# Attention and expert mixture on one core: GpSimd's row scatters placed between its weight subtractions

## The chip, the cores and the metric

The kernel runs on one core of a Trainium2 chip. The metric is device time in microseconds (us), median of several runs. Lower is better.

## What is computed

One layer of attention, then one mixture of experts, each behind a layer norm without gain and with a residual, on x of 8 x 512 tokens with 128 channels. Cut to what matters:

```python
x = x + attention(layernorm(x))            # 16 heads, rotary, causal
xf = layernorm(x).reshape(-1, 128)         # 4096 tokens
shared = gelu(xf @ w1s) * (xf @ w2s) @ w3s # hidden 512
idx = argmax(xf @ Wg, axis=-1)             # 8 experts, one for each token
for e in range(8):
    y = gelu(xf @ W1[e]) * (xf @ W2[e]) @ W3[e]
    final = final + where(idx == e, y, 0)
x = x + (shared + final)
```

## The kernel before

All engines are programmed by hand: each has its own list of instructions, run in order, and semaphores tie the lists together. Products in float32 precision are made of three matmuls of a high part and a low part of each operand. `attention` runs first (to about 760 us of the profile) and is not touched. `mixture` has three stages.

1. Routing. VectorE (DVE) makes from the logits the slot of each token in a list sorted by expert (`slot_u`). The semaphore `slotted` tells that it is ready.
2. The shared expert, in eight steps b, one for each batch of 512 tokens. These steps are called frames here. A frame has four chunks of 128 hidden units. For a chunk, TensorE (PE) makes the two hidden products (`ps_h`, six matmuls), ScalarE (ACT) the gelu (L1292), DVE the product `hid` (printed `acts`, L1437), ACT its high part `ht_hi` (L1297), DVE its low part `ht_lo` (L1441), and PE adds to `ps_y` (three matmuls). In each frame but the last ACT also makes the high part of the next batch's input (`fxt_hi`) and DVE the low part (`fxt_lo`, L1374); `sr` counts the batches that DVE has added into `x_res` (L1446). `fxt_lo` and `ht_lo` are the two DVE instructions of this stage with both inputs in SBUF; the others take one from PSUM. Beside this, the weights of the eight routed experts are split, one expert in each frame: SyncE (SP) loads them into one half of `w_raw` (even experts half 0, odd experts half 1), ACT makes the high part (L1303, semaphore `whi`), and GpSimd (POOL) the low part `we_lo` in six subtractions of 256 columns (L1241, semaphore `wlo`). POOL also writes the 4096 normed rows to `routed` in DRAM, at their slots, in 32 scatters of 128 rows (L1235, semaphore `spread`), four for each expert, ahead of that expert's subtractions.
3. The routed experts: 39 tiles of 128 rows, each loaded from `routed`, put through its expert on PE, ACT and DVE, and scattered to the output. It begins when PE has seen `wlo` of all eight experts, the last `sr`, and its first rows. SP loads these after the last scatter has landed.

The order on SP's queue matters twice: in frame b it waits for `wlo` of that expert before it loads the expert after the next into the same half of `w_raw`, with loads of `xt_raw` behind it, and at the end it waits for `spread` before the first rows.

```python
sp.wait_ge(wlo, b + 1)
sp.dma_start(w_raw[:, v, :], ...).then_inc(in_w[v], 16)
```

```python
pe.wait_ge(owned, 1)
pe.wait_ge(wlo, E)
pe.wait_ge(sr, BATCH + 2)
```

Of the kernel before, what the change touches and what calls it, by code (L numbers as in the profile page):

```python
# [6 lines left out]
F32 = mybir.dt.float32  # L7
# [5 lines left out]
ALU = mybir.AluOpType  # L13
# [9 lines left out]
QT = SEQ // P  # L23
# [1047 lines left out]
def mixture(nc, ctx, x_res, xn2, logits, xt2_all, routed, base, w_shared, w_experts, consts, out):  # L1071

    def sb(name, shape, dt):
        return ctx.enter_context(nc.sbuf_tensor(name, shape, dt))

    def sem(name):
        return ctx.enter_context(nc.semaphore(name))

    E, T = EXPERTS, TILES
    WALL = 3 * INTER  # L1080
    PIECE = INTER // 2
    ws_hi = sb("ws_hi", [P, WALL], F32R)
    ws_lo = sb("ws_lo", [P, WALL], F32R)
    w_raw = sb("w_raw", [P, 2, WALL], F32)
    we = sb("we", [P, 2, E, WALL], F32R)
    we_hi, we_lo = we[:, 0, :, :], we[:, 1, :, :]
# [13 lines left out]
    slot_u = sb("slot_u", [P, T], U32)  # L1100
# [30 lines left out]
    wlo = sem("wlo")  # L1131
# [5 lines left out]
    spread = sem("spread")  # L1137
# [91 lines left out]
    @block.gpsimd  # L1229
    def _(pool):  # L1230
        nc.gpsimd.memset(yt[:, 1, :], 0.0).then_inc(zero, 1)
        pool.wait_ge(slotted, 2)
        for b in range(BATCH):
            for t in range(QT * b, QT * (b + 1)):
                nc.gpsimd.indirect_dma_start(  # L1235
                    out=routed, out_offset=bass.IndirectOffsetOnAxis(ap=slot_u[:, t:t + 1], axis=0),
                    in_=xn2[:, QT + t, :], in_offset=None).then_inc(spread, 16)
            pool.wait_ge(whi, b + 1)
            for first in range(0, WALL, PIECE):
                part = slice(first, first + PIECE)  # L1240
                ins = nc.gpsimd.tensor_tensor(we_lo[:, b, part], w_raw[:, b % 2, part], we_hi[:, b, part].bitcast(F32), ALU.subtract)  # L1241
            ins.then_inc(wlo, 1)

        bound = pool.to_reg(TOKENS - 1)

        def gather(k, v):

            pool.wait_ge(rin[v], 16 * k + 16)
            nc.gpsimd.indirect_dma_start(
                out=res[:, v, :], out_offset=None, in_=base,  # L1250
                in_offset=bass.IndirectOffsetOnAxis(ap=rows[:, v, EMB:ROW].bitcast(U32), axis=0),
                bounds_check=bound, oob_is_err=False).then_inc(gin[v], 16)

        def scatter(k, v):
            pool.wait_ge(ra, RING * k + v + 3)
            nc.gpsimd.indirect_dma_start(  # L1256
                out=out, out_offset=bass.IndirectOffsetOnAxis(ap=rows[:, v, EMB:ROW].bitcast(U32), axis=0),
                in_=res[:, v, :], in_offset=None, bounds_check=bound, oob_is_err=False).then_inc(outd[v], 16)

        pool.wait_ge(sr, BATCH + 2)  # L1260
        nc.gpsimd.memset(res[:, :, :], 0.0).then_inc(zero, 1)
        pool.wait_ge(zero, 2)
        pool.wait_ge(based, 16 * BATCH)
        for v in range(AHEAD):
            gather(0, v)

        def turn(k, last):
            for v in range(LAST if last else RING):
                if v + AHEAD < (LAST if last else RING):
                    gather(k, v + AHEAD)  # L1270
                elif not last:
                    gather(k + 1, v + AHEAD - RING)
                scatter(k, v)

        for k in range(TURNS):
            turn(k, k == TURNS - 1)
# [440 lines left out]
```

## Time and profile before

| | us |
|---|---|
| time, median of 3 runs (1017.33 to 1018.2) | 1017.72 |
| the profiled execution's own time | 1017.63 |
| its span in the profile | 1015.8 |
| PE busy | 894.7 (88%) |
| DVE busy | 792.3 (78%) |
| ACT busy | 762.2 (75%) |
| POOL busy | 770.4 (76%) |

The profile is of one execution. Its time stands 1.83 us above its span. Busy shares are averages over stages with different limits, so they don't tell which engine a stage waits for. The stage of the change lies between 776.9 us, when POOL's first scatter starts, and 881.94 us, when PE starts on the first routed tile.

### The profile page before, as it was taken

The page shows a single profiled execution, that of the slowest core. Times are in us where ns is not written, and L with a number is a line of the kernel's source. Part 1 is how long each engine was busy: PE and PEld are TensorE (multiplying, and loading weights), DVE is VectorE, ACT ScalarE, POOL GpSimd, SP SyncE. Part 2 cuts the span into 40 slices and gives each one's busy share as a digit, 9 for nine tenths or more (in the row PEclk, how much of TensorE's full clock was granted, in tenths as well). Part 3 has the DMA queues.
Part 4 walks back from the last instruction along what each step waited for, and adds up shares of the span by engine and source line. Part 5 has one row for each costly group of instructions (what it writes and reads, how often), then busy time and mean ns, then how long its engine had stood idle before and what let it go on. Part 6 is the DMA issues. An engine that isn't in the chain of part 4 may idle for free. (4 is left out here: it accounts for less than half of the span.)

```text
span 1015.8 us, 26057 instructions
## 1 busy us (share of the span) xinstructions
PE 894.7 (88%) x8765; PEld 669.6 (66%) x8765; DVE 792.3 (78%) x2120; ACT 762.2 (75%) x1997; POOL 770.4 (76%) x513
## 2 busy tenths in 40 slices
PE   3499999999999999999999999999955888599995
PEld 1376777666677776767676677776634666388884
DVE  4888888888888888888898888888756777466663
ACT  3499989989998999998998999998823555244442
POOL 3599889979988988998898899889103677456664
PEclk9599999999999999999999999999986899799998
DMA  7472333322243332234323233432303443212220
GB/s 263 98 130 64 96 87 79 92 68 65 68 107 88 75 84 64 66 78 106 88 65 84 64 81 82 104 72 64 85 28 128 125 125 114 61 46 62 68 62 7
DMA packets 71842, 86.18 MB, mean 85 GB/s; under 512 B 13184, under 2 KB 57222, under 8 KB 71456
## 3 DMA queue, kind: packets, MB, share of 16 engines
q1 hardware_dynamic: 68192, 78.19, 30.6%
q0 software_dynamic: 3520, 6.32, 2.1%
q8 instruction: 74, 1.21, 0.5%
q14 instruction: 56, 0.46, 0.2%
HBM read 20.98 MB, written 11.70 MB: 32 GB/s over the span
## 5 line engine op out<-in xcount | busy, mean ns | idle before, releaser
L509 ACT ACTIVATE probs<-masked,negmax 128x128 f32<-128x128 f32 (+3 forms) x512 | 290.5, 574 | 61.9 <-DVE negmax L684 59.4
L684 DVE CUSTOM_DVE_ANT_0 masked<-ps_s,causal,exp_down 128x128 f32<-128x128 f32 (+3 forms) x512 | 269.4, 545 | 46.1 <-PE ps_s L933 41.1
L692 DVE TENSOR_TENSOR pt_lo<-ps_pt,pt_hi 128x384 f16<-128x384 f32 (+1 forms) x384 | 230.2, 600 | 59.0 <-ACT pt_hi L518 55.0
L942 PE MATMUL ps_pt<-ident,probs 128*128 128x128 f32 x1280 | 218.1, 285 | 5.0 <-ACT probs L509 3.1
L933 PE MATMUL ps_s<-stack 128*128 128x128 f16 (+3 forms) x1024 | 203.1, 301 | 10.9 <-DVE wo_lo L810 10.5
L956 PEld LDWEIGHTS ps_o<-v_parts,pt_hi 128*128 128x128 f16 x2560 | 146.8, 98 | 85.6 <-DVE pt_lo L692 28.0
L518 ACT CAST pt_hi<-ps_pt 128x384 f16<-128x384 f32 (+1 forms) x384 | 198.1, 516 | 0.9 <-PE ps_pt L942 0.9
L390 POOL TENSOR_TENSOR rot<-prod 128x1024 f32<-128x1024 f32 x62 | 147.3, 2376 | 55.2 <-issue 52.8
L956 PE MATMUL ps_o<-v_parts,pt_hi 128*128 128x64 f16 x2560 | 163.9, 193 | 10.6 <-DVE pt_lo L692 10.6
L375 POOL TENSOR_TENSOR prod<-k_half,rope 128x1024 f32<-128x1024 f32 x64 | 150.8, 2378 | 17.4 <-ACT k_half L482 17.4
L956 PE MATMUL ps_o<-v_parts,pt_lo 128*128 128x64 f16 x1280 | 152.4, 193 | 0.0
L942 PEld LDWEIGHTS ps_pt<-ident,probs 128*128 128x128 f32 x1280 | 134.1, 141 | 11.5 <-ACT probs L509 10.8
L956 PEld LDWEIGHTS ps_o<-v_parts,pt_lo 128*128 128x128 f16 x1280 | 115.9, 98 | 0.0
L509 ACT ACTIVATION_READ_ACCUMULATOR probs<-masked,negmax 128x1 f32 x512 | 105.7, 206 | 0.0
L933 PEld LDWEIGHTS ps_s<-stack 128*128 128x128 f16 x1024 | 89.7, 98 | 16.3 <-issue 10.6
L382 POOL TENSOR_TENSOR prod<-qa_half,rope 128x1024 f32<-128x1024 f32 x30 | 71.0, 2367 | 5.8 <-ACT qa_half L488 5.8
L405 POOL TENSOR_TENSOR halves<-rot,halves 128x1024 f16<-128x1024 f32 x31 | 66.8, 2156 | 2.5
L401 POOL CAST halves<-rot 128x1024 f16<-128x1024 f32 x62 | 65.1, 1050 | 4.0
L410 POOL TENSOR_TENSOR halves<-rot,halves 128x1024 f16<-128x1024 f32 x31 | 66.2, 2134 | 2.5
L1256 POOL DMA_INDIRECT out_dram<-res,rows x39 | 39.7, 1018 | 32.3 <-DVE res L1488 32.3
L1339 ACT ACTIVATE acts<-ps_h 128x512 f32<-128x512 f32 x39 | 23.3, 598 | 49.6 <-PE ps_h L1518 47.4
L1477 DVE TENSOR_TENSOR acts<-ps_h,acts 128x512 f32<-128x512 f32 x39 | 27.0, 692 | 40.9 <-ACT acts L1339 40.9
(193 smaller groups left out, 2035.7 us busy)
## 6 DMA issues: line engine op xcount, KB each, us to landing
stack<-halves SPq DMA_DIRECT2D x512, 96.0 KB, 2.2
w_raw<-w_experts_dram SPq DMA_DIRECT2D x8, 768.0 KB, 4.8
routed<-zero_row SPq DMA_DIRECT2D x1, 2515.5 KB, 18.2
rows<-routed SPq DMA_DIRECT2D x39, 64.5 KB, 1.8
xn<-xn_t SPq DMA_DIRECT2D x9, 256.0 KB, 2.7
xt_all<-xt SPq DMA_DIRECT2D x9, 256.0 KB, 2.7
rope<-rope_dram SPq DMA_DIRECT2D x1, 2048.0 KB, 10.2
xt_raw<-xt_all SPq DMA_DIRECT2D x8, 256.0 KB, 3.7
```

The lines of the kernel that those rows point to most:

```text
L375: nc.gpsimd.tensor_tensor(prod[:, 0, ab, :, :], k_half[:, ab:ab + 1, :].broadcast_to([P, 2, SEQ]), rope[:, 0, ab, :, :], ALU.mult).then_in ...
L382: nc.gpsimd.tensor_tensor(prod[:, 1, 0, :, :], qa_half[:, :].unsqueeze(1).broadcast_to([P, 2, SEQ]), rope[:, 1, 0, :, :], ALU.mult).then_i ...
L390: nc.gpsimd.tensor_tensor(rot[:, kq, :, :], prod[:, kq, 0, :, :], prod[:, kq, 1, :, :], ALU.add).then_inc(radd, 1)
L405: nc.gpsimd.tensor_tensor(halves[G % 2][:, :, 3, :], rot[:, 0, :, :], halves[G % 2][:, :, 0, :], ALU.subtract).then_inc(rlo, 1)
L410: nc.gpsimd.tensor_tensor(halves[G % 2][:, :, 2, :], rot[:, 1, :, :], halves[G % 2][:, :, 1, :], ALU.subtract).then_inc(rlo, 1)
L509: last = nc.scalar.activation(probs[u][:, cols], masked[u][:, cols], ACT.Exp, bias=negmax[:, par, i, h:h + 1], scale=-1.0, accum_out=rowsu ...
L518: nc.scalar.copy(pt_hi[u][:, :, :].rearrange("p k q -> p (k q)"), ps_pt[:, j % 2, 0:len(UNITS[u]) * P]).then_inc(pthi, 1)
L684: last = nc.vector.tensor_tensor_reduce(out=masked[u][:, cols], in0=ps_s[:, j % 2, cols], in1=causal[:, SEQ - P * (i + 1):], scale=exp_dow ...
L692: nc.vector.tensor_tensor(pt_lo[u][:, :, :].rearrange("p k q -> p (k q)"), ps_pt[:, j % 2, 0:len(UNITS[u]) * P], pt_hi[u][:, :, :].rearran ...
L933: last = nc.tensor.matmul(ps_s[:, j % 2, cols], st[:, part, q0:q0 + P], st[:, 0, 0:w], start=(part == 1), stop=(part == 2))
L942: last = nc.tensor.transpose(ps_pt[:, j % 2, k * P:(k + 1) * P], probs[u][:, k * P:(k + 1) * P], ident[:, :])
L956: last = nc.tensor.matmul(out, pt[:, blk, :], v_parts[:, par, v, k, h * DHEAD:(h + 1) * DHEAD], start=(k == 0 and pt is pt_hi[u] and v == ...
```

## The change

POOL issues the same 32 scatters and the same 48 subtractions in another order. Before, an expert's four scatters came in a row and then its six subtractions in a row. Now the expert's first scatter comes first, then subtractions 0 and 1, a scatter, subtraction 2, a scatter, subtractions 3 and 4, a scatter, and subtraction 5, which signals `wlo`. The wait for `whi` stands ahead of subtraction 0, so only one scatter of an expert is now ahead of that wait.

```diff
         for b in range(BATCH):
-            for t in range(QT * b, QT * (b + 1)):
-                nc.gpsimd.indirect_dma_start(
-                    out=routed, out_offset=bass.IndirectOffsetOnAxis(ap=slot_u[:, t:t + 1], axis=0),
-                    in_=xn2[:, QT + t, :], in_offset=None).then_inc(spread, 16)
+            spread_tile(QT * b)
             pool.wait_ge(whi, b + 1)
-            for first in range(0, WALL, PIECE):
-                part = slice(first, first + PIECE)
-                ins = nc.gpsimd.tensor_tensor(we_lo[:, b, part], w_raw[:, b % 2, part], we_hi[:, b, part].bitcast(F32), ALU.subtract)
-            ins.then_inc(wlo, 1)
+            w_low(b, 0)
+            w_low(b, 1)
+            spread_tile(QT * b + 1)
+            w_low(b, 2)
+            spread_tile(QT * b + 2)
+            w_low(b, 3)
+            w_low(b, 4)
+            spread_tile(QT * b + 3)
+            w_low(b, 5).then_inc(wlo, 1)
```

`spread_tile(t)` is the scatter of tile t and `w_low(e, piece)` the subtraction of one piece, both with the operands that they had. The lists of PE, DVE, ACT and SP stay as they were.

POOL at the start of the shared stage, the first two experts, before (`DMA routed` is a scatter, `TENSOR_TENSOR we` a subtraction):

```order
L1231 MEMSET res 128x512
L1235 DMA routed<-xn,slot_u 4992x129 [waits slotted]
L1235 DMA routed<-xn,slot_u 4992x129 x3
L1241 TENSOR_TENSOR we<-w_raw,we 128x256 [waits whi]
L1241 TENSOR_TENSOR we<-w_raw,we 128x256 x5
L1235 DMA routed<-xn,slot_u 4992x129 x4
L1241 TENSOR_TENSOR we<-w_raw,we 128x256 [waits whi]
L1241 TENSOR_TENSOR we<-w_raw,we 128x256 x5
```

The same place in the changed kernel, the first expert and the start of the second:

```order
L1231 MEMSET res 128x512
L1235 DMA routed<-xn,slot_u 4992x129 [waits slotted]
L1241 TENSOR_TENSOR we<-w_raw,we 128x256 [waits whi]
L1241 TENSOR_TENSOR we<-w_raw,we 128x256
L1235 DMA routed<-xn,slot_u 4992x129
L1241 TENSOR_TENSOR we<-w_raw,we 128x256
L1235 DMA routed<-xn,slot_u 4992x129
L1241 TENSOR_TENSOR we<-w_raw,we 128x256 x2
L1235 DMA routed<-xn,slot_u 4992x129
L1241 TENSOR_TENSOR we<-w_raw,we 128x256
L1235 DMA routed<-xn,slot_u 4992x129
L1241 TENSOR_TENSOR we<-w_raw,we 128x256 [waits whi]
```

Three of an expert's scatters have moved behind its wait for `whi`, and no more than two subtractions stand in a row.

POOL at the end of the stage, the last expert and the first instruction of the next stage, before:

```order
L1235 DMA routed<-xn,slot_u 4992x129 x4
L1241 TENSOR_TENSOR we<-w_raw,we 128x256 [waits whi]
L1241 TENSOR_TENSOR we<-w_raw,we 128x256 x5
L1261 MEMSET res 128x1024 [waits sr]
L1249 DMA res<-base,rows 128x128 [waits rin0,based,zero]
```

The same place in the changed kernel (its lines from here on are 12 higher):

```order
L1235 DMA routed<-xn,slot_u 4992x129
L1241 TENSOR_TENSOR we<-w_raw,we 128x256 [waits whi]
L1241 TENSOR_TENSOR we<-w_raw,we 128x256
L1235 DMA routed<-xn,slot_u 4992x129
L1241 TENSOR_TENSOR we<-w_raw,we 128x256
L1235 DMA routed<-xn,slot_u 4992x129
L1241 TENSOR_TENSOR we<-w_raw,we 128x256 x2
L1235 DMA routed<-xn,slot_u 4992x129
L1241 TENSOR_TENSOR we<-w_raw,we 128x256
L1273 MEMSET res 128x1024 [waits sr]
L1261 DMA res<-base,rows 128x128 [waits rin0,based,zero]
```

The last scatter, for which SP waits before it loads the first rows, now has only one subtraction behind it, where it had six.

## Rows read from the trace of the kernel before

**Rows 1.** The page: span, and the chain that ended last, by engine.

```profile
span 1015.8 us, 26057 instructions
PE 13%; DVE 7%; ACT 2%; issue 1%; DMA 1%; POOLq 0%; POOL 0%; SPq 0%; ACTq 0%
```

**Rows 2.** Windows: from one fxt_lo to the next; columns in the first row.

```profile
core 0: us, PE busy (x) PEld busy (x) DVE busy (x) ACT busy (x) POOL busy (x), PEclk, DMA share, GB/s
783.90:794.08 10.18, 10.18 (x48) 8.39 (x47) 7.70 (x11) 6.95 (x12) 9.08 (x11) 1.00 0.38 124
794.08:809.66 15.58, 11.38 (x40) 8.82 (x40) 10.54 (x11) 7.13 (x12) 8.65 (x11) 0.78 0.31 90
...
844.52:858.88 14.36, 9.78 (x39) 7.94 (x39) 10.52 (x10) 7.13 (x12) 8.63 (x11) 0.88 0.31 96
...
869.06:881.94 12.88, 4.46 (x12) 2.41 (x11) 6.55 (x4) 1.66 (x3) 4.96 (x7) 0.64 0.25 64
881.94:1015.80 133.86, 115.06 (x741) 99.92 (x741) 77.81 (x195) 52.27 (x117) 79.54 (x78) 0.95 0.19 50
```

**Rows 3.** Waits, 776 to 882 us: us in total, times, longest.

```profile
POOL we L1241 <- ACT we L1303: 16.9, 4, 5.9
PE ps_h L1516 <- DVE fxt_lo L1374: 14.0, 6, 4.6
```

**Rows 4.** Timeline of POOL: start, us, what, times [idle before it].

```profile
793.99 4.13 POOL L1241 TENSOR_TENSOR we<-w_raw,we 128x256 fp32r<-128x256 f32 x6
798.28 1.25 POOL L1235 DMA_INDIRECT routed<-xn,slot_u  x1 [0.16 <-issue]
...
809.20 5.58 POOL L1241 TENSOR_TENSOR we<-w_raw,we 128x256 fp32r<-128x256 f32 x6 [5.86 <-ACT we L1303]
814.93 0.98 POOL L1235 DMA_INDIRECT routed<-xn,slot_u  x1 [0.16 <-issue]
...
867.98 0.96 POOL L1235 DMA_INDIRECT routed<-xn,slot_u  x1 [0.30 <-issue]
```

**Rows 5.** Timeline of DVE, an even frame and the start of an odd one.

```profile
809.66 0.82 DVE L1374 TENSOR_TENSOR fxt_lo<-xt_raw,fxt_hi 128x512 fp32r<-128x512 f32 x1 [0.59 <-ACT fxt_hi L1287]
810.40 1.22 DVE L1441 TENSOR_TENSOR ht_lo<-acts,ht_hi 128x512 fp32r<-128x512 f32 x1
811.54 0.68 DVE L1437 TENSOR_TENSOR acts<-ps_h,acts 128x512 f32<-128x512 f32 x1
812.91 1.27 DVE L1441 TENSOR_TENSOR ht_lo<-acts,ht_hi 128x512 fp32r<-128x512 f32 x1 [0.69 <-ACT ht_hi L1297]
...
815.46 0.69 DVE L1441 TENSOR_TENSOR ht_lo<-acts,ht_hi 128x512 fp32r<-128x512 f32 x1 [0.69 <-ACT ht_hi L1297]
...
819.83 4.57 DVE L1374 TENSOR_TENSOR fxt_lo<-xt_raw,fxt_hi 128x512 fp32r<-128x512 f32 x1 [0.42 <-ACT fxt_hi L1287]
```

**Rows 6.** Timeline of POOL in narrow windows: two single subtractions of the first expert.

```profile
784.13 1.19 POOL L1241 TENSOR_TENSOR we<-w_raw,we 128x256 fp32r<-128x256 f32 x1
...
787.14 0.74 POOL L1241 TENSOR_TENSOR we<-w_raw,we 128x256 fp32r<-128x256 f32 x1
```

**Rows 7.** Timeline of ACT at the end of an even frame.

```profile
816.79 0.62 ACT L1297 CAST ht_hi<-acts 128x512 fp32r<-128x512 f32 x1 [0.38 <-DVE acts L1437]
...
817.81 1.47 ACT L1303 CAST we<-w_raw 128x1536 fp32r<-128x1536 f32 x1
819.18 0.62 ACT L1287 CAST fxt_hi<-xt_raw 128x512 fp32r<-128x512 f32 x1
```

**Rows 8.** DMA issues, 776 to 890 us: times, KB each, us to landing.

```profile
w_raw<-w_experts_dram SPq DMA_DIRECT2D x6, 768.0 KB, 4.6
...
rows<-routed SPq DMA_DIRECT2D x8, 64.5 KB, 2.0
```

**Rows 9.** Timeline of SP: issue of the first rows.

```profile
870.60 1.28 SPq L1186 DMA_DIRECT2D rows<-routed  x3
```

**Rows 10.** The chain that ended last, at the start of the routed experts.

```profile
879.84 2.10 issue
```

More of the change, by code:

```diff
@@ L1232, in _, with spread_tile, w_low @@
         pool.wait_ge(slotted, 2)
+        def spread_tile(t):
+            nc.gpsimd.indirect_dma_start(
+                out=routed, out_offset=bass.IndirectOffsetOnAxis(ap=slot_u[:, t:t + 1], axis=0),
+                in_=xn2[:, QT + t, :], in_offset=None).then_inc(spread, 16)
+        def w_low(e, piece):
+            part = slice(piece * PIECE, (piece + 1) * PIECE)
+            return nc.gpsimd.tensor_tensor(we_lo[:, e, part], w_raw[:, e % 2, part], we_hi[:, e, part].bitcast(F32), ALU.subtract)
         for b in range(BATCH):
-            for t in range(QT * b, QT * (b + 1)):
-                nc.gpsimd.indirect_dma_start(
-                    out=routed, out_offset=bass.IndirectOffsetOnAxis(ap=slot_u[:, t:t + 1], axis=0),
-                    in_=xn2[:, QT + t, :], in_offset=None).then_inc(spread, 16)
+            spread_tile(QT * b)
             pool.wait_ge(whi, b + 1)
-            for first in range(0, WALL, PIECE):
-                part = slice(first, first + PIECE)
-                ins = nc.gpsimd.tensor_tensor(we_lo[:, b, part], w_raw[:, b % 2, part], we_hi[:, b, part].bitcast(F32), ALU.subtract)
-            ins.then_inc(wlo, 1)
+            w_low(b, 0)
[7 more added lines that the diff above has]
+            w_low(b, 5).then_inc(wlo, 1)
         bound = pool.to_reg(TOKENS - 1)
```

## The prediction

> **What bounds the kernel now.** The page gives a span of 1015.8 us, and its chain that ended last speaks for PE, with DVE second, over all stages [rows 1]. That says nothing of the one stage in which this change works, so I cut that stage by windows, at the starts of DVE's `fxt_lo` instructions [rows 2]. Each interval holds one step of the shared expert. The reader is to see two lengths: with an even expert on POOL 10.18 us, with an odd one 15.58 or 14.36. DVE does the same work in both, yet is "busy" 7.70 us in the one and 10.5 in the other, and PE's granted clock is 1.00 in the one and 0.78 or 0.88 in the other.
>
> The timeline of DVE shows why. The odd interval opens with an `fxt_lo` of 4.57 us, where that of the even one takes 0.82 [rows 5]; the stage has four such holds, all alike. POOL's six subtractions take 4.13 us just then, against 5.58 in an even interval [rows 4]. So DVE is held until all six are done, and in the even interval the two take turns: a subtraction takes 0.74 us alone and 1.19 when DVE got in ahead of it [rows 6], and `ht_lo` takes 1.22 and 1.27 instead of 0.69 [rows 5]. What differs is how POOL came to its first subtraction: in even intervals after a wait for ACT (5.86 us in the one shown, four such waits in all, 16.9 us) [rows 3, 4], in odd ones straight from a scatter. PE waits for `fxt_lo` 14.0 us in all, up to 4.6 at once [rows 3], and its clock has fallen when it resumes.
>
> DVE is thus the engine that sets the end of this stage, through a port it shares with POOL. POOL itself is idle at times.
>
> **The change, replayed on rows.** Nothing is added or removed: 32 scatters and 48 subtractions stay. What changes is how long DVE can be held at once. I replay one interval with t = 0 at the time when `fxt_lo` asks for its inputs. Durations: a subtraction 0.70 (4.13 / 6 = 0.69, and 5.58 is six of 0.70 with three delays of 0.46), DVE's hold of the port about 0.55 (its 0.82 less the part of 0.24 that it waited), a scatter 0.16 + 0.98, or 0.16 + 1.25 where DVE was waiting when it began [rows 4]. From the end of one `ht_lo` to the next one's request it is 812.91 - 811.62 = 1.29 us [rows 5]. POOL's first subtraction starts at 809.20, which is t = -0.46 [rows 4, 5].
>
> - Subtraction 0 to 0.24, `fxt_lo` gets in, subtraction 1 to 1.4, the first `ht_lo` to 1.96: as in rows 5. Scatter to 2.8.
> - The second `ht_lo` asks at 3.25, subtraction 2 runs 2.84 to 3.54, so it ends at 4.1 (0.3 late). Scatter to 4.95.
> - Subtractions 3 and 4 follow a scatter without a wait, so I take them as holding DVE through both, 4.98 to 6.38. The third `ht_lo` asks at 5.4 and ends at 6.93: 1.0 late. Scatter to 7.8.
> - The fourth `ht_lo` asks at 8.22. Subtraction 5 runs 7.8 to 8.5. This delay is free: ACT starts its `ht_hi` 0.65 before that request, and from there through `w_high` to the next `fxt_lo` it is 819.83 - 816.79 = 3.04 us whatever DVE does [rows 5, 7]. So the next `fxt_lo` asks at 8.22 - 0.65 + 3.04 = 10.6.
> - POOL's scatter for the next expert ends at 9.9. `w_high` ends 819.83 - (817.81 + 1.47) = 0.55 before that `fxt_lo`, at 10.05 [rows 7]. POOL waits 0.1, and the pattern repeats.
>
> An interval is then 10.6 us. Without any conflict it would be about 10.17 - 0.13 - 0.53 - 0.58 = 8.9 [rows 5], and before, the mean of seven is (869.06 - 783.90) / 7 = 12.17 [rows 2]. From 783.90, seven intervals of 10.6 end at 858.1 instead of 869.06: 11.0 us gained.
>
> The tail: before, 12.88 us pass from the last held DVE instruction to PE's first routed tile [rows 2], of which 2.10 is PE's own issue behind its waits [rows 10]. After, with t = 0 at that instruction, there is no `fxt_lo` and DVE soon falls quiet. POOL runs subtractions 0 and 1 to 1.5, a scatter to 2.6, subtraction 2 to 3.5, a scatter to 4.6, subtractions 3 and 4 to 6.0, the last scatter to 7.2, and subtraction 5 to 7.9. `wlo` frees PE at 7.9 + 2.1 = 10.0. The last scatter takes 870.60 - 868.94 = 1.66 us until SP sees it [rows 4, 9], and the first rows 2.0 more [rows 8]: 7.2 + 1.66 + 2.0 = 10.9. This ends last. So what is late next is POOL's own list, where before it was `sr`; the tail is 10.9, 2.0 us less. The routed stage's 133.86 us [rows 2] has other bounds and the same work; it starts after an idle PE in both.
>
> Two edits at no cost. `wlo` now comes at t = 8.5 instead of 5.1, and the next load into this half of `w_raw`, with a load of `xt_raw` queued behind it on SP, starts then; it lands at 8.5 + 4.6 = 13.1 [rows 8] and ACT wants it for `w_high` of the interval after, 2.02 before its `fxt_lo` [rows 7]: 21.2 - 2.0 = 19.2. The cover is 6 us; were it gone, each further us would hold ACT and with it the next `fxt_lo` by as much. And three of the first expert's scatters wait for its `whi`, but nobody reads `routed` before all 32 have landed.
>
> Sum: 1015.8 - 11.0 - 2.0 = 1002.8 of span, with the execution's 1.83 us beside it 1004.6. The profiled execution (1017.63) stands 0.09 below the median of before, so I leave it there.
>
> **A rule beside the rows.** The shared port is described by the Trainium skill ("SBUF — State Buffer", section "Who interferes with whom"): a DVE instruction with two SBUF inputs contends with a GpSimd instruction that reads SBUF, and the holder keeps the port for its whole instruction. The even intervals agree (each waits out one subtraction); the odd ones do not, since the wait there is 4.57 us, six subtractions. By the rule alone the third `ht_lo` above would wait for one subtraction and not two.
>
> **The rivals.**
>
> - *DVE always gets in after one subtraction, in pairs behind a scatter too.* For it: every even interval; against it: the odd ones. The third `ht_lo` then ends at 6.2, the next `fxt_lo` asks at 9.9, and POOL, whose list now takes 10.0, is as long. Seven intervals of 9.9 are 4.9 us less: 999.7.
> - *Small waits add up and the clock falls.* A held pair costs up to 1.4 where I count 0.24, or PE's clock falls in gaps. For it: after the 4.6 us wait the clock needs a good part of the next interval; an odd interval less its stall of 3.9 and less 8.9 leaves 1.6 to 2.8 us for that [rows 2]. Against it: the routed stage is 86% busy at a clock of 0.95 [rows 2], and I see no gap over 1 us in the replay. At 1 us for each interval: 1011 to 1012.
> - *POOL becomes the bound and the kernel is slower.* Its bare list is 4 x (0.16 + 0.98) + 6 x 0.70 = 8.8 us for an expert. Each of five DVE instructions that meets it can cost 0.55 at a subtraction and 0.27 at the scatter behind it, at most 4.1 together: 12.9. Before stands (881.94 - 783.90 - 10.9) / 7 = 12.45 as the point from which this decides, or 4.4 of the five meetings at full price. At 12.9: 7 x 12.9 + 10.9 = 101.2 against 98.0, so 1020.8. Against it: the replay has one meeting of the first kind and four of the second, 1.6 us.
> - *The change doesn't touch the stall.* The two kinds of interval also differ in the half of `w_raw`, and nothing in this trace parts that from what POOL did before. Then odd intervals and the tail stay, and the four even ones go from 10.2 to 10.6: 1019.3.
>
> **How the numbers follow.** My replay (1002 to 1008) 0.47; turns after each subtraction (998 to 1002) 0.24; small waits and clock (1008 to 1014) 0.13; POOL as the bound, slower, 0.06; stall untouched 0.05; below 998, intervals near the 8.9 without conflict, 0.05 (7 x 8.9 gives 992.7). The time predicted is 1004.6. The range 997 to 1013 leaves out the slow cases, the bottom one and the edge of the clock's. Of the slow cases' 0.11, 0.03 falls within 0.2%, which is about what a measurement of this kernel can tell from no change; with the top edge of the clock's case I say faster 0.87, same 0.05, slower 0.08.
>
> **What the changed profile would show.** No DVE instruction of this stage above about 2 us, where there were four of 4.6. `ht_lo` and `fxt_lo` between 0.69 and 1.9. Intervals nearly alike, 10 to 11 us, no longer two kinds; PEclk 1.00 in all of them. POOL's subtractions no longer preceded by waits of 5 us but of under 1, and SP's wait for `spread` or PE's for `wlo` ending the stage in place of `sr`. First routed tile at 869, with 133.9 us behind it. I am wrong if POOL's list takes over 12 us for an expert, if a DVE instruction is held across a scatter, or if the clock falls between chunks.

## The result and the profile after

| | before | after |
|---|---|---|
| median, us | 1017.33 (1014.36 to 1018.2, 5 runs) | 1007.19 (1005.5 to 1008.78, 5 runs) |
| profiled execution: time, span | 1017.63, 1015.8 | 1006.05, 1004.2 |
| stage, first scatter to first routed tile | 776.91 to 881.94: 105.0 | 777.53 to 870.32: 92.8 |

The ratio of after to before is 0.990 (0.987 to 0.993): 10 us faster. In the two profiled executions the stage is 12.2 us shorter; it starts 0.6 us later, in a part that the change doesn't touch, and the routed stage behind it is as long as before (133.88 against 133.86 us). The lengths of whole executions vary by several us outside this stage, so below a kernel's time is given as its ratio to the kernel before, measured beside it, and kernels are compared among each other by the length of this stage.

The page after: busy times of PE, DVE, ACT and POOL, and the chain that ended last by engine and by line.

```profile
PE 891.0 (89%) x8765; PEld 666.1 (66%) x8765; DVE 778.6 (78%) x2120; ACT 761.5 (76%) x1997; POOL 778.6 (78%) x513
...
PE 11%; POOL 8%; DVE 1%; issue 1%; DMA 1%; ACT 1%; POOLq 0%; SPq 0%
POOL we L1241 4%; POOL routed L1235 3%; PE ps_y L1622 2%; PE ps_h L1528 2%; PE ps_h L1530 2%; PE ps_h L1529 2%; PE ps_t L1611 2%; PE ps_y L1624 1%; PE ps_x L1597 1%; DMA acts<-w_shared_dram 0%; DMA routed<-xn,slot_u 0%; DVE acts L1489 0%; ACT acts L1351 0%; DMA rows<-routed 0%; DVE ws_lo L1409 0%
```

POOL, at 0% of this chain before [rows 1], now holds 8% of it, nearly all by the two lines that the change reorders, and DVE has gone from 7% to 1%. The windows from one `fxt_lo` to the next, as in [rows 2], show the other half:

```profile
784.54:794.59 10.05, 10.01 (x46) 7.91 (x44) 7.90 (x11) 6.83 (x12) 9.31 (x10) 1.00 0.06 21
794.59:805.29 10.70, 9.19 (x40) 6.92 (x40) 8.15 (x11) 6.73 (x12) 10.03 (x10) 1.00 0.37 124
...
825.08:836.63 11.55, 8.97 (x40) 7.07 (x40) 6.84 (x10) 7.11 (x12) 10.61 (x12) 1.00 0.53 161
...
858.05:870.32 12.27, 3.08 (x10) 1.69 (x11) 2.88 (x4) 1.67 (x3) 10.06 (x11) 0.65 0.18 52
870.32:1004.20 133.88, 115.09 (x741) 99.95 (x741) 77.74 (x195) 52.26 (x117) 79.62 (x78) 0.95 0.19 53
```

No interval of 14 to 16 us is left, DVE's busy time lies between 6.8 and 8.2 in all seven, and the granted clock stays at 1.00 but in one interval (0.84, behind the one of 11.55 us). The seven take (858.05 - 784.54) / 7 = 10.50 us each. The timelines of DVE and POOL in one of them, against [rows 5] and [rows 4]:

```profile
794.59 1.10 DVE L1386 TENSOR_TENSOR fxt_lo<-xt_raw,fxt_hi 128x512 fp32r<-128x512 f32 x1
795.61 1.22 DVE L1453 TENSOR_TENSOR ht_lo<-acts,ht_hi 128x512 fp32r<-128x512 f32 x1
...
798.12 1.11 DVE L1453 TENSOR_TENSOR ht_lo<-acts,ht_hi 128x512 fp32r<-128x512 f32 x1 [0.69 <-ACT ht_hi L1309]
```

```profile
794.06 0.98 POOL L1235 DMA_INDIRECT routed<-xn,slot_u  x1 [0.16 <-issue]
795.08 2.35 POOL L1241 TENSOR_TENSOR we<-w_raw,we 128x256 fp32r<-128x256 f32 x2
797.59 0.98 POOL L1235 DMA_INDIRECT routed<-xn,slot_u  x1 [0.16 <-issue]
798.61 1.21 POOL L1241 TENSOR_TENSOR we<-w_raw,we 128x256 fp32r<-128x256 f32 x1
```

The longest DVE instruction of the two kinds in the whole stage is 1.23 us. The third row of DVE shows a wait that I hadn't priced: `ht_lo` asks at 798.12, in the middle of a scatter, and takes 1.11 instead of 0.69; its end, 799.23, less 0.69 is where the scatter ends (798.57), so it got the port there, and the subtraction behind waits for it (1.21). In the kernel before, an `ht_lo` that asked at the same point of a scatter with another scatter behind it took 0.69 [rows 4, 5].

The waits of the stage, and the chain at its end:

```profile
PE ps_x L1597 <- DMA rows<-routed: 6.6, 1, 6.6
POOL we L1241 <- ACT we L1315: 5.3, 1, 5.3
...
ACT we L1315 <- DMA w_raw<-w_experts_dram: 1.1, 1, 1.1
```

```profile
866.18 2.32 DMA routed<-xn,slot_u
868.52 1.76 DMA rows<-routed
870.32 0.49 PE ps_x L1597
```

POOL waits for ACT once, at the first expert; before it did so four times [rows 3]. From then on it never stops: its list of 48 subtractions and 31 scatters runs from 784.08 to 867.92 without a wait, and PE stands idle for 6.6 us until the rows that hang on the last scatter have come. The last `sr` was there at 864.5.

### The profile page after: what moved, and what is told of

Same layout as the page of the kernel before. It is cut to its first block and busy times, and to the rows that moved or that the text cites. A ratio compares the mean times of both kernels' runs of the same rounds, so it can differ in the third digit from the quotient of the medians.

```text
span 1004.2 us, 26057 instructions
## 1 busy us (share of the span) xinstructions
PE 891.0 (89%) x8765; PEld 666.1 (66%) x8765; DVE 778.6 (78%) x2120; ACT 761.5 (76%) x1997; POOL 778.6 (78%) x513
## 3 DMA queue, kind: packets, MB, share of 16 engines
q8 instruction: 74, 1.21, 0.5%
## 5 line engine op out<-in xcount | busy, mean ns | idle before, releaser
L933 PE MATMUL ps_s<-stack 128*128 128x128 f16 (+3 forms) x1024 | 203.1, 301 | 10.3 <-DVE wo_lo L810 10.1
L956 PE MATMUL ps_o<-v_parts,pt_hi 128*128 128x64 f16 x2560 | 163.8, 193 | 10.6 <-DVE pt_lo L692 10.6
L375 POOL TENSOR_TENSOR prod<-k_half,rope 128x1024 f32<-128x1024 f32 x64 | 150.5, 2373 | 17.6 <-ACT k_half L482 17.6
L942 PEld LDWEIGHTS ps_pt<-ident,probs 128*128 128x128 f32 x1280 | 134.2, 141 | 11.5 <-ACT probs L509 10.8
L933 PEld LDWEIGHTS ps_s<-stack 128*128 128x128 f16 x1024 | 89.7, 98 | 15.5 <-issue 10.1
```

The costliest lines, as they stand in the source:

```text
L375: nc.gpsimd.tensor_tensor(prod[:, 0, ab, :, :], k_half[:, ab:ab + 1, :].broadcast_to([P, 2, SEQ]), rope[:, 0, ab, :, :], ALU.mult).then_in ...
L933: last = nc.tensor.matmul(ps_s[:, j % 2, cols], st[:, part, q0:q0 + P], st[:, 0, 0:w], start=(part == 1), stop=(part == 2))
L942: last = nc.tensor.transpose(ps_pt[:, j % 2, k * P:(k + 1) * P], probs[u][:, k * P:(k + 1) * P], ident[:, :])
L956: last = nc.tensor.matmul(out, pt[:, blk, :], v_parts[:, par, v, k, h * DHEAD:(h + 1) * DHEAD], start=(k == 0 and pt is pt_hi[u] and v == ...
```

## The experiments

Of twelve runs, some ask who bounds the stage, the others what holds DVE. The stage is from the first scatter to PE's first routed tile. Pairs, threes and sixes are subtractions that stand two, three or six in a row on POOL. A hold is a DVE instruction that waits for POOL past the subtraction that it met.

| kernel | stage | intervals | ratio to before |
|---|---|---|---|
| before | 105.0 | 10.2, 14.4 to 15.6 | |
| changed | 92.8 | 9.4 to 11.6 | 0.990 (0.987 to 0.993) |
| halves exchanged | 105.2 | 10.2, 14.5 to 15.7 | 0.998 (0.995 to 1.002) |
| one memset between | 105.4 | 10.2, 14.5 to 15.7 | 1.000 (0.997 to 1.002) |
| ten memsets between | 90.1 | 10.0 to 11.7 | 0.986 (0.980 to 0.991) |
| eight scatters ahead | 104.2 | 10.2 to 15.5 | one run, 1020.94 us (before: 1017.77) |
| threes | 87.8 and 87.7 | 10.0 to 10.2 | 0.983 (0.979 to 0.988), then 0.985 (0.982 to 0.987) |
| pairs, two scatters ahead | 91.7 | 9.5 to 10.7 | 0.988 (0.981 to 0.994) |
| threes, one and three ahead | 91.8 | 9.9 to 12.4 | 0.988 (0.981 to 0.995) |
| four ahead | 88.8 | 9.4 to 11.5 | 0.986 (0.982 to 0.989) |
| four ahead, threes | 90.2 | 10.1 to 10.2 | 0.987 (0.983 to 0.991) |
| four ahead, wide pieces | 90.9 | 10.5 to 10.6 | 0.989 (0.985 to 0.994) |
| no later scatters | 87.1 | 10.1 to 10.2 | one run, 1000.07 us (before: 1018.72) |

### Does the hold belong to a half of w_raw?

```diff
-sp.dma_start(w_raw[:, v, :], ...)
+sp.dma_start(w_raw[:, 1 - v, :], ...)
-... w_raw[:, b % 2, part] ...
+... w_raw[:, 1 - b % 2, part] ...
```

and the same in ACT's copy.

> The kernel before, with the halves of w_raw exchanged: even experts in half 1, odd experts in half 0. If the hold belongs to the subtractions in a row behind scatters, as I think, the four holds of 4.57 to 4.59 us stay where they are, in the intervals of odd experts, which now read half 0: odd intervals 14.4 to 15.6 us, even ones 10.2, time 1014 to 1018. If the hold belongs to half 1, it moves to the intervals of even experts.

The windows of the first two intervals of this kernel:

```profile
786.37:796.52 10.15, 10.10 (x44) 7.27 (x42) 7.68 (x10) 6.73 (x12) 9.06 (x11) 1.00 0.36 124
796.52:811.00 14.48, 9.90 (x39) 8.02 (x39) 10.52 (x10) 7.14 (x12) 8.63 (x11) 0.88 0.34 97
```

The holds stay with the odd experts (4.58, 4.56, 4.57, 4.57 us). The rival "the change doesn't touch the stall", by way of the buffer, is refuted.

### Does a memset behind the scatters break it?

```diff
+            nc.gpsimd.memset(gap[:, b:b + 1], 0.0)
             pool.wait_ge(whi, b + 1)
```

> The kernel before, with a GpSimd memset of one column between an expert's four scatters and its six subtractions. If DVE is held because the subtractions come straight from a scatter, the four holds of 4.6 us fall to waits of one subtraction (1.2 to 1.3 us for the instruction), odd intervals go to about 10.5 and the time to 1003 to 1008. If six in a row without a wait for ACT is what holds DVE, whatever stands ahead, the holds stay at 4.6 and the time at that of before.

The first odd interval:

```profile
795.07 4.60 DVE L1376 TENSOR_TENSOR fxt_lo<-xt_raw,fxt_hi 128x512 fp32r<-128x512 f32 x1 [0.42 <-ACT fxt_hi L1289]
```

```profile
794.95 0.12 POOL L1239 MEMSET gap<- 128x1 f32 x1
795.01 1.42 POOL L1243 TENSOR_TENSOR we<-w_raw,we 128x256 fp32r<-128x256 f32 x2
```

Four holds of 4.60 remain. DVE asks 0.06 us after the first subtraction starts. So the instruction that stands just ahead of the subtractions doesn't decide it.

### Does a later arrival break it?

```diff
+            for i in range(10):
+                nc.gpsimd.memset(gap[:, b, i:i + 1], 0.0)
             pool.wait_ge(whi, b + 1)
```

> The kernel before with ten memsets of one column between an expert's four scatters and its six subtractions, to bring GpSimd 0.3 to 0.5 us later to its first subtraction. In the kernel before, each held DVE instruction asked 0.09 to 0.11 us after the first subtraction's start. If who asks first at that moment decides, DVE is now first, the two take turns and holds of 4.6 us are gone from the intervals where the order is so reversed; time 1003 to 1010. If six in a row behind a scatter hold DVE whatever the moment, four holds of 4.6 us stay and the time is that of before.

```profile
793.25 0.69 DVE L1377 TENSOR_TENSOR fxt_lo<-xt_raw,fxt_hi 128x512 fp32r<-128x512 f32 x1 [0.42 <-ACT fxt_hi L1290]
793.86 1.22 DVE L1444 TENSOR_TENSOR ht_lo<-acts,ht_hi 128x512 fp32r<-128x512 f32 x1
```

```profile
793.12 0.42 POOL L1240 MEMSET gap<- 128x1 f32 x10
793.43 4.79 POOL L1244 TENSOR_TENSOR we<-w_raw,we 128x256 fp32r<-128x256 f32 x5
```

The memsets cost 0.4 us an expert and the kernel becomes 1.4% faster, with the order of the kernel before. DVE asks at 793.25, 0.18 ahead of the first subtraction; the two then take turns through all six. No hold of 4.6 us is left. Three others appear where DVE first meets the run in its second subtraction: 3.44, 2.06 and 3.43 us. The one of 2.06 got in behind the fourth of the six.

### Is it odd experts, or POOL's arrival?

```diff
+        for t in range(QT):
+            spread_tile(t)
         for b in range(BATCH):
+            if b < BATCH - 1:
+                for t in range(QT):
+                    spread_tile(QT * (b + 1) + t)
             pool.wait_ge(whi, b + 1)
```

with the six subtractions in a row behind it, as in the kernel before.

> The kernel before with each group of four scatters one expert earlier: eight ahead of the first expert's subtractions, none behind the seventh's. GpSimd then comes to the first expert's six subtractions straight from a scatter, with their high part ready. If what holds DVE is that arrival and not the odd place, the first hold of 4.6 us comes with the first expert (an even interval), and holds alternate from there: experts 0, 2, 4, 6. If odd intervals as such are held, they stay with experts 1, 3, 5, 7.

```profile
799.53 3.68 DVE L1451 TENSOR_TENSOR ht_lo<-acts,ht_hi 128x512 fp32r<-128x512 f32 x1 [0.69 <-ACT ht_hi L1307]
...
807.55 5.03 DVE L1451 TENSOR_TENSOR ht_lo<-acts,ht_hi 128x512 fp32r<-128x512 f32 x1
```

```profile
806.90 0.95 POOL L1235 DMA_INDIRECT routed<-xn,slot_u  x1 [0.30 <-issue]
807.88 4.15 POOL L1241 TENSOR_TENSOR we<-w_raw,we 128x256 fp32r<-128x256 f32 x6
```

Neither expectation was met in full. The first expert was not held, though POOL came straight from a scatter: DVE had the port when its first subtraction began. Experts 1 and 2 were, then 4 and 6. So the holds aren't tied to odd experts, and coming straight from a scatter doesn't suffice. The hold of 5.03 us began 0.65 us into a scatter and ran across the rest of it and six subtractions.

### Run length and scatters ahead

Threes: two scatters, three subtractions, two scatters, three subtractions for each expert.

```diff
             spread_tile(QT * b)
+            spread_tile(QT * b + 1)
             pool.wait_ge(whi, b + 1)
-            w_low(b, 0)
-            w_low(b, 1)
-            spread_tile(QT * b + 1)
-            w_low(b, 2)
+            for piece in range(3):
+                w_low(b, piece)
             spread_tile(QT * b + 2)
+            spread_tile(QT * b + 3)
             w_low(b, 3)
             w_low(b, 4)
-            spread_tile(QT * b + 3)
             w_low(b, 5).then_inc(wlo, 1)
```

> Per expert: two scatters, three subtractions, two scatters, three subtractions. If a run of subtractions behind a scatter holds DVE to its end, DVE instructions of up to 3 x 0.70 + 0.55 = 2.6 us appear and the time is above that of the changed kernel, 1007 to 1012. If DVE gets in after each subtraction whenever the run is short, as with pairs in the changed kernel, none is above 1.3 us, GpSimd's list is the bound as there, and the time is 1004 to 1008.

> The kernel with threes in a row once more, with more runs, as it gave the shortest stage of all that keep the scatters: 87.8 us from the first scatter to the first routed tile, against 92.8 in the changed kernel. If that is its pattern and not one execution's luck, the stage is again 87 to 89 us with intervals of 10.2 us, and the ratio to the kernel before is 0.981 to 0.987. If the pattern depends on the moment at which GpSimd and DVE meet, the intervals vary from 10.2 to 12 and the ratio is that of the changed kernel, 0.987 to 0.993.

Timelines of the repeated run, DVE and POOL:

```profile
801.30 1.57 DVE L1452 TENSOR_TENSOR ht_lo<-acts,ht_hi 128x512 fp32r<-128x512 f32 x1 [0.69 <-ACT ht_hi L1308]
...
806.56 1.66 DVE L1452 TENSOR_TENSOR ht_lo<-acts,ht_hi 128x512 fp32r<-128x512 f32 x1 [0.69 <-ACT ht_hi L1308]
```

```profile
800.18 2.13 POOL L1241 TENSOR_TENSOR we<-w_raw,we 128x256 fp32r<-128x256 f32 x3
...
805.53 2.13 POOL L1241 TENSOR_TENSOR we<-w_raw,we 128x256 fp32r<-128x256 f32 x3
```

From the fourth run of threes on, twelve in each execution show this one pattern: DVE asks in the second subtraction (1.0 to 1.1 us into the run), waits through the third, and gets the port at the run's end. It is held less than I expected (1.7, not 2.6), since it never asks at the start. The stage is the shortest of all that keep every scatter, twice, and the repeated run's median is 1001.33 us. I had expected it slower than the changed kernel if runs hold DVE, and they do hold it. What the profile shows in its place is a shorter list on POOL, which has fewer turns to lose in: its subtractions take 37.9 us in all against 43.6 in the changed kernel, its scatters 37.9 against 36.3, and from the first subtraction to the last it takes 79.5 against 83.8. It ends together with the last `sr` (862.79 and 862.71), so both bound this kernel.

Pairs, two scatters ahead (per expert: two scatters, a pair, a scatter, a pair, a scatter, a pair):

> Per expert: two scatters, a pair of subtractions, a scatter, a pair, a scatter, a pair. In the run with threes in a row every three had two scatters ahead and held DVE to its end; in the changed kernel every pair had one scatter ahead and none held DVE. If the number of scatters ahead decides, a DVE instruction that asks during the first subtraction of a pair behind two scatters waits for both (up to 1.9 us in all), and behind one scatter for one only (up to 1.3). If the length of the run decides, no pair holds DVE. Time in either case 1003 to 1008, as GpSimd's list is the bound.

Threes, one and three ahead (one scatter, three subtractions, three scatters, three subtractions):

> Per expert: one scatter, three subtractions, three scatters, three subtractions. If the number of scatters ahead decides, only the second three of each expert hold DVE to their end, and in the first three DVE gets in after one subtraction. If the length of the run decides, both threes hold it. Time 1001 to 1008.

Pairs never cost DVE more than one subtraction, whether one scatter stood ahead or two: where DVE asked 0.23 to 0.59 into the first, it got in behind the first (instruction times of 0.72 to 1.12). With one scatter ahead of a three, it got in after the first subtraction where it asked at 0.23 or 0.40, and was held to the end once, asking at 0.24 (2.40 us in all). Once it was held from the scatter ahead, across the rest of it and all three:

```profile
825.96 0.70 DVE L1384 TENSOR_TENSOR fxt_lo<-xt_raw,fxt_hi 128x512 fp32r<-128x512 f32 x1 [0.28 <-ACT fxt_hi L1297]
826.59 3.03 DVE L1451 TENSOR_TENSOR ht_lo<-acts,ht_hi 128x512 fp32r<-128x512 f32 x1
```

```profile
825.94 0.98 POOL L1235 DMA_INDIRECT routed<-xn,slot_u  x1 [0.16 <-issue]
826.95 2.11 POOL L1241 TENSOR_TENSOR we<-w_raw,we 128x256 fp32r<-128x256 f32 x3
```

With three ahead it was held where it asked in the second subtraction (four times, 1.65 or 1.66), and got in where it asked at 0.43 or 0.69. Neither number alone decides.

### Is POOL's list the bound of the changed kernel?

Four ahead: the first expert's four scatters where POOL was idle, and the other 28 placed as in the change over the first seven experts.

```diff
+        for t in range(QT):
+            spread_tile(t)
         for b in range(BATCH):
-            spread_tile(QT * b)
             pool.wait_ge(whi, b + 1)
             w_low(b, 0)
             w_low(b, 1)
-            spread_tile(QT * b + 1)
+            if more: spread_tile(QT * (b + 1))
```

and so on, with `more` false for the last expert.

> The changed kernel with all four scatters of the first expert ahead of the wait for its high part, where GpSimd was idle for 5.33 us, and the other 28 between the subtractions of the first seven experts; the last expert has none. If GpSimd's list is the bound in the changed kernel, it ends three scatters earlier, 3 x 1.2 = 3.6 us, the last subtraction and not the landing of a scatter starts the routed stage, and the time is 3 to 5 us below the changed kernel's. If DVE's chain is the bound, the time is the changed kernel's within 1 us.

The stage falls from 92.8 to 88.8 us, 4.0 us for three scatters and a tail that no longer waits for a landing. The end of the stage on POOL, DVE and PE:

```profile
861.57 4.12 POOL L1241 TENSOR_TENSOR we<-w_raw,we 128x256 fp32r<-128x256 f32 x6
863.82 0.69 DVE L1465 TENSOR_TENSOR x_res<-ps_t,x_res 128x512 f32<-128x512 f32 x1 [3.14 <-PE ps_t L1566]
867.52 0.45 PE L1604 MATMUL ps_x<-ident,rows 128*128 128x128 f32 x1 [3.74 <-issue]
```

POOL's list is the bound here too. It ends at 865.69, 1.2 us behind `sr`, and PE starts 1.8 us behind the list but 3.0 behind `sr`; in the kernel before, where `sr` came last, PE started 2.1 us behind it. The whole-run ratios, 0.986 (0.982 to 0.989) and 0.990 (0.987 to 0.993), agree with the 4 us but overlap.

> The first expert's four scatters ahead of its wait, as in the run with four ahead, and then threes: three subtractions, two scatters, three subtractions, two scatters, with none at the last expert. If GpSimd's list is the bound in both, the two gains add: the stage from the first scatter to the first routed tile was 87.8 us with threes and 88.8 with four ahead; the list is three scatters (3.6 us) shorter, so 84 to 85 us and a time 2 to 4 us below that of the threes. If DVE's chain takes over, the stage stays at 87 or more.

The gains don't add. The list now ends at 860.66, but `sr` at 865.43, and PE starts 2.1 us behind it: DVE's chain is the bound here. Its intervals are those of the threes, 10.2 us, and the last expert, with no scatters, is six subtractions in a row, which DVE meets in the second:

```profile
857.64 3.57 DVE L1457 TENSOR_TENSOR ht_lo<-acts,ht_hi 128x512 fp32r<-128x512 f32 x1 [0.69 <-ACT ht_hi L1313]
```

Wide pieces: four ahead, with `PIECE = INTER`, so three subtractions of 512 columns for each expert, a scatter behind the first and the second and two behind the third:

> Four scatters ahead of the first expert, and each expert's low part in three subtractions of 512 columns instead of six of 256, each with a scatter behind it. If DVE is held for one whole instruction, it now waits up to about 1.35 us for the port, an instruction of up to 1.9 us, and never more; GpSimd's list loses some of its turns with DVE. The list ends at or before that of the run with four ahead (80.4 us from its first subtraction), the stage takes 87 to 89 us and the time is within 2 us of that run's. If long instructions cost DVE more than they save GpSimd, DVE's chain ends the stage, later, at 90 us or more.

```profile
800.06 0.85 DVE L1456 TENSOR_TENSOR ht_lo<-acts,ht_hi 128x512 fp32r<-128x512 f32 x1 [0.69 <-ACT ht_hi L1312]
...
802.20 1.46 DVE L1456 TENSOR_TENSOR ht_lo<-acts,ht_hi 128x512 fp32r<-128x512 f32 x1 [0.69 <-ACT ht_hi L1312]
```

In seven intervals DVE waits for the rest of one wide subtraction of 1.30 us, which starts at 801.80 in the second row, and no longer. POOL now has time to wait for ACT 1.1 us at each expert, and DVE's chain is the bound: the intervals are 10.5 us, the stage 90.9.

No later scatters, six subtractions in a row for each expert:

> Leaves out 28 of the 32 scatters (all but the first expert's), so that the rows of most tokens never reach the routed stage; the wait for them is cut to the four that are left. Six subtractions in a row for each expert, nothing else on GpSimd. If arriving straight from a scatter is what leads to holds, GpSimd now always comes from a wait for ACT, no DVE instruction is above 1.3 us although six stand in a row, and all intervals are 10.2 us, as the even ones of the kernel before; the stage from first scatter to first routed tile is 85 to 86 us. If six in a row hold DVE by themselves in every other interval, holds of 4.6 us stay.

```profile
783.25:793.40 10.15, 10.15 (x48) 8.34 (x47) 7.60 (x10) 6.93 (x12) 5.58 (x7) 1.00 0.31 105
793.40:803.55 10.15, 9.71 (x42) 6.92 (x41) 7.60 (x11) 6.73 (x12) 5.58 (x7) 1.00 0.37 105
```

Forty-eight subtractions in sixes and no hold: where POOL comes from a wait for ACT, the first meeting is 0.46 us into the first subtraction and the two take turns. The stage of 87.1 us is 1 to 2 us longer than I expected. It is only 0.6 to 0.7 us shorter than that of the threes with all their scatters. The output of this kernel is not the layer's, so only this stage of it is compared.

### What the meetings have in common

Over all profiles with pieces of 256 columns, by the moment at which DVE first asks in a run of subtractions. Spans on POOL are rough in the profile, so the offsets tell the rows of the table apart and no more:

| DVE first asks | what follows |
|---|---|
| up to 0.49 us before the first subtraction begins | DVE goes first, then turns; twice held to the end (5.03 and 3.03 us, both asked 0.65 us into the scatter, right behind `fxt_lo`) |
| 0.23 to 0.69 us into the first | gets in behind it, then turns; once held to the end (at 0.24) |
| 0.06 to 0.11 into the first, run of six | held to the end, 4.6 us, each time |
| in the second, run of three or six | held to the end of the run, but once to the fourth of six |

Once the two take turns in a run, they do so to its end. The table is an account of what was seen; why the port passes over a waiting DVE in the third and fourth rows, and in the exceptions to the first two, stays open.

## Why the prediction was right, and where its steps missed

It gave 1004.6 us (997 to 1013) and the median is 1007.19; the profiled execution is 1006.05 against 1004.6 computed for it.

- **The bound before** was read rightly: DVE held by POOL's sixes. The run with ten memsets keeps the order of the kernel before, shifts the moment of meeting, and gains as much as the change.
- **"Straight from a scatter."** As the cause of a hold this step failed, and with it the price of the pair (3, 4). With eight scatters ahead POOL came to the first expert straight from a scatter, and DVE was not held; what the runs tie the holds to is the moment at which DVE first asks.
- **Interval of 10.6.** The mean measured is 10.50, but by other parts, and that it comes so near is in part luck. I let subtractions 3 and 4 hold DVE as a pair (1.0 us late). No pair did so in the changed kernel: asking 0.40 into one, DVE got in behind its first subtraction (0.92 us). In its place stand waits of 0.42 for a scatter with a subtraction behind it, which the sum did not have. And the intervals are not alike: five average 10.2, and the mean is 10.5 by the one of 11.55 and the one of 10.92 behind it.
- **"POOL waits 0.1, and the pattern repeats."** This step failed. POOL never waits after the first expert. Bare, its list is 48 x 0.70 + 31 x 1.14 = 68.9 us; it took 83.8, so meetings cost 14.9 us, 1.9 for each expert where the replay had 1.6. Its pace is (859.62 - 784.08) / 7 = 10.8 us for an expert. At the last expert it starts 859.62 - 858.05 = 1.6 us behind the DVE instruction that opens the interval instead of 0.46 ahead of it.
- **Tail of 10.9.** Measured 12.3; this is that lag of 2 us less 0.6. That it is the last scatter, its landing and the rows which end it, in place of `sr`, was right: 866.18, 2.32 us, 1.76 us.
- **"The cover is 6 us"** for the reload of `w_raw`. This failed too, mostly by the same lag. In the interval from 825.08 the load is issued at 827.43, 12.7 us after the start of its expert's interval (814.72) where the replay had 8.5. It takes 6.0 us instead of 4.6, with two base writes and an `xt_raw` load beside it, and ACT is there at 17.6 instead of 19.2. ACT waits 1.11 us for it and 1.04 for `xt_raw`, and this is the interval of 11.55 us.
- **The rivals.** "DVE always gets in after one subtraction" described the pairs rightly, but its 999.7 us did not come, since POOL's list was then the bound. By the rule of the Trainium skill ("SBUF — State Buffer", section "Who interferes with whom"), that the holder keeps the port for its whole instruction, pairs and wide pieces agree (1.46 us for a DVE instruction that asked 0.40 into a piece of 1.30); the sixes of the kernel before and the threes don't, where DVE waits past the instruction that it met. "POOL becomes the bound" came true in its mechanism and not in its price: 10.8 us for an expert and not 12.9, so no slower kernel. "Small waits and the clock" shows in one interval (10.92 us, at a clock of 0.84). The untouched stall is refuted by the exchanged halves and by the change itself.

## What to carry to other kernels

Where GpSimd and VectorE both read two operands from SBUF, look for VectorE instructions several times longer than their kind: a busy engine there is a waiting one. How long GpSimd's run is mattered less here than the moment at which VectorE first met it, so try a shift of a few tenths of a us as well as another order. And an order that breaks runs up makes each meeting cheap but more frequent, for both engines: check that the other engine's list has not become the bound.

## What the runs showed of the hardware

- A VectorE instruction with two SBUF inputs that asks 0.53 us into a scatter of 0.98 us waits for its end if a subtraction stands right behind it (1.11 us instead of 0.69), and not if another scatter does (0.69). Asked up to 0.14 us into the scatter, it doesn't wait either (0.69).
- Ten memsets of one column took GpSimd 0.42 us and ended four holds of VectorE of 4.6 us; three of 2.1 to 3.4 us stood in their place.
- A VectorE instruction took up to 5.03 us, held across the last 0.3 us of a scatter and six subtractions of 0.71 to 0.75 us.
